# Loads in another order, a second x1 buffer, norms copied on chip, ACT copies and smaller parts in a two-layer graph kernel

## The diff under test

1. SP's order in an attention step: adjL of the next step first (after `s_expL`), then adjU's window (after `s_qk_used`), then adjU's lower half (after `s_expB`), then the x pair, then norms to read back (now in even steps, of the pair four steps back), then the store of x1.
2. x1 has two places by the step's parity, with a semaphore each; `attend` waits for the store of two steps back. All stores are on SP's queue; the last two stand behind the loads of the mean's first four tiles.
3. The norms of the last pair of tiles are all copied on chip (`norms_beside` twice, eight small copies each), none read back.
4. `points_high` (16 operations) moves from POOL to ACT, between the casts of the first chain. `point_roots` is split into `norm_roots` and `product_roots`; in the last batch `norm_roots` stands ahead of the last `product_out`.
5. VectorE's small operations of the first batch are split further (`points_series` in two, `points_factor` into kept, length, conformal and scale) and stand in front of the third and fourth score chunk, some after `tiles_out`.
6. POOL computes the mask's factor in `far_part` itself, and writes the pushed-out block by memset instead of a copy; the tiles `factor` and `pushed` go.

Cut to its core:

```diff
 # SP
             def x1_store(s):
 
                 sp.wait_ge(s_csq, s.n + 1)
-                sp.dma_start(x1_halves[s.tile(HALFWAY)], x1[:, :, :]).then_inc(s_x1_out, 16)
+                sp.dma_start(x1_halves[s.tile(HALFWAY)], x1[:, s.par]).then_inc(s_x1_out[s.par], 16)
             def norms_back(m, stored):
 
-                sp.wait_ge(s_x1_out, 16 * stored)
+                for half in range(2):
+                    sp.wait_ge(s_x1_out[half], 16 * stored)
 ...
                     if is_step(s, HT - 1):
                         sp.wait_ge(s_expL, HT - 1)
                         mean_adj(0, first_adj[0], d_adj[0])
-                    if not is_step(s, HT - 1):
+                    else:
+                        wait(sp, s_expL, s.n)
+                        sp.dma_start(adjL[:, nxt.par], adj_t[nxt.tile(HALFWAY)]).then_inc(s_adjL[nxt.par], 16)
                         sp.wait_ge(s_qk_used, (HC + 1) * s.n + HC)
                         sp.dma_start(adjU[:, HALF:N], adj_t[nxt.tile(HALFWAY) + HT][:, HALF:N]).then_inc(s_window, 16)
-                        wait(sp, s_expL, s.n)
-                        sp.dma_start(adjL[:, nxt.par], adj_t[nxt.tile(HALFWAY)]).then_inc(s_adjL[nxt.par], 16)
-                    if after(s, 1):
-                        x1_store(s.plus(-2))
-                    x_pair(s)
-                    if not is_step(s, HT - 1):
                         sp.wait_ge(s_expB, s.n + 1)
                         sp.sem_inc(s_sync_seen, 1)
                         sp.dma_start(adjU[:, 0:HALF], adj_t[nxt.tile(HALFWAY) + HT][:, 0:HALF]).then_inc(s_beside, 16)
-                    if s.par == 1 and after(s, 1) and not is_step(s, HT - 1):
-                        norms_back(s.plus(-3).m, s.n - 1)
+                    x_pair(s)
+                    if s.par == 0 and after(s, 3):
+                        norms_back(s.plus(-4).m, s.plus(-4).m + 1)
+                    if after(s, 1):
+                        x1_store(s.plus(-2))
                 steps(sp, step)
                 sp.wait_ge(s_expB, HT)
                 sp.wait_ge(s_qk_used, (HC + 1) * (HT - 1) + HC)
                 mean_adj(1, first_adj[1], d_adj_1)
-                norms_back(PAIRS - 2, HT - 2)
+                norms_back(PAIRS - 2, PAIRS - 1)
                 sp.wait_ge(s_expL, HT)
                 mean_adj(2, first_adj[2], d_adj[1])
-                sp.wait_ge(s_x1_last[0], 16)
-                for a in range(0, QD, 2):
-                    norms_of(PAIRS - 1, a, s_norms[1])
                 sp.wait_ge(s_qk, (HC + 1) * HT)
                 mean_adj(3, first_adj[3], d_adj_3)
-                sp.wait_ge(s_x1_last[1], 16)
+                x1_store(step_at(HT - 2))
+                x1_store(step_at(HT - 1))
+                for half in range(2):
+                    sp.wait_ge(s_x1_out[half], 16 * PAIRS)
 # POOL: points_high leaves, and
-                    pool.tensor_scalar(factor[:, :], same[:, s.par, :], 1.0 - FAR, FAR, ALU.mult, ALU.add)
-                    pool.drain()
                     wait(pool, s_maxL, s.n)
                     always(pool)
-                    pool.tensor_tensor(far_part[:, :], adjL_t[:, s.par, low, :], factor[:, :], ALU.mult)
+                    pool.tensor_scalar(far_part[:, :], same[:, s.par, :], 1.0 - FAR, FAR, ALU.mult, ALU.add)
                     pool.drain()
-                    pool.tensor_copy(adjL_t[:, s.par, low, :], pushed[:, :]).then_inc(s_pushed, 1)
+                    pool.tensor_tensor(far_part[:, :], adjL_t[:, s.par, low, :], far_part[:, :], ALU.mult)
+                    pool.drain()
+                    pool.memset(adjL_t[:, s.par, low, :], PUSHED_OUT).then_inc(s_pushed, 1)
 # ACT
-            def point_roots(batch):
+            def norm_roots(batch):
                 c = BATCH_COLS[batch]
-                act.wait_ge(s_msq, (2 * BATCH_END[batch]))
                 act.activation(quarters(roots[:, 0])[c], norms_slots[..., 0][c], ACT.Sqrt, bias=ln_eps[:, 0:1])
                 act.activation(quarters(roots[:, 1])[c], norms_slots[..., 1][c], ACT.Sqrt)
+
+            def product_roots(batch):
+                c = BATCH_COLS[batch]
+                act.wait_ge(s_msq, 2 * BATCH_END[batch])
                 act.activation(quarters(roots[:, 2])[c], msq_slots[c], ACT.Sqrt).then_inc(s_fa, 1)
+
+            def points_high(m):
+
+                for u in range(QD):
+                    t = u * PAIRS + m
+                    act.activation(X_hi[:, t, 0:D], product[:, t, 0:D], ACT.Copy, scale=v[8][:, t:t + 1]).then_inc(s_hi, 1)
 ...
-                point_roots(1)
+                product_roots(1)
                 adj_high(3)
                 point_logs(1)
                 adj_high(4)
                 adj_high(5)
                 point_tanh(1)
-                for n in range(6, FIRST):
+                adj_high(6)
+                act.wait_ge(s_scale, 2)
+                points_high(4)
+                adj_high(7)
+                points_high(5)
+                adj_high(8)
+                points_high(6)
+                points_high(7)
+                for n in range(9, FIRST):
                     adj_high(n)
                     if n > 12:
                         mean_out(n - 13, (n - 13) % 2)
 ...
-                    for n, function_of in enumerate((point_roots, point_logs, point_tanh)):
-                        if is_step(s, HT - 6 + n):
-                            if n == 0:
-                                act.wait_ge(s_norms[0], 16 * QD * BATCH_END[0])
-                            function_of(0)
+                    if is_step(s, HT - 6):
+                        act.wait_ge(s_norms[0], 16 * QD * BATCH_END[0])
+                        norm_roots(0)
+                        product_roots(0)
+                    if is_step(s, HT - 5):
+                        point_logs(0)
+                    if is_step(s, HT - 4):
+                        point_tanh(0)
                     if last_step:
                         product_out(s.plus(-3))
 ...
                 cent_squares(step_at(HT - 1))
-                x1_store(step_at(HT - 1))
                 cent_copy(step_at(HT - 1), 0)
                 adj_high(2)
                 product_out(step_at(HT - 3))
                 product_out(step_at(HT - 2), 6)
+                act.wait_ge(s_norms[1], 16 * QD * (PAIRS - 1 - BATCH_END[0]))
+                act.wait_ge(s_beside_norms, 2)
+                norm_roots(1)
                 product_out(step_at(HT - 1), 0)
-                act.wait_ge(s_norms[1], 16 * (QD * (PAIRS - BATCH_END[0]) - QD // 2))
-                act.wait_ge(s_beside_norms, 1)
                 mean_part()
             with act.Else():
 # VectorE
 ...
-                wait(dve, s_x1_out, 16 * s.n if stored is None else 16 * stored)
-                if stored is not None:
-                    dve.wait_ge(s_x1_last[0], 16)
+                wait(dve, s_x1_out[s.par], 16 * s.m)
 ...
-                tt(v6, v3, v3, ALU.mult)
 ...
-                dve.scalar_tensor_tensor(out=v7, in0=v7, scalar=1.0, in1=v3, op0=ALU.add, op1=ALU.mult)
+                if first:
+                    tt(v6, v3, v3, ALU.mult)
+                    dve.drain()
+                    ts(v7, v6, 1.0 / 13, None, ALU.mult)
+                    dve.drain()
+                    dve.scalar_tensor_tensor(out=v7, in0=v7, scalar=1.0 / 11, in1=v6, op0=ALU.add, op1=ALU.mult)
+                    dve.drain()
+                if last:
+                    for c in (9, 7, 5, 3):
+                        dve.scalar_tensor_tensor(out=v7, in0=v7, scalar=1.0 / c, in1=v6, op0=ALU.add, op1=ALU.mult)
+                        dve.drain()
+                    dve.scalar_tensor_tensor(out=v7, in0=v7, scalar=1.0, in1=v3, op0=ALU.add, op1=ALU.mult)
 ...
 # scores_upper
-                        if c == 2 and between is not None:
-                            between()
+                        if c >= 2 and between is not None:
+                            between(c)
 ...
+                def early_points(s, c):
+
+                    if is_step(s, HT - 5) and c == 2:
+                        points_norms(0)
+                    if is_step(s, HT - 5) and c == 3:
+                        points_series(0, last=False)
+                    if is_step(s, HT - 4) and c == 2:
+                        points_series(0, first=False)
+                    if is_step(s, HT - 4) and c == 3:
+                        points_ratio(0)
+                    if is_step(s, HT - 4) and c == HC:
+                        points_argument(0)
+                    if is_step(s, HT - 3) and c == 2:
+                        points_kept(0)
+                        points_length(0)
+                    if is_step(s, HT - 3) and c == 3:
+                        points_conformal(0)
+                    if is_step(s, HT - 3) and c == HC:
+                        points_scale(0)
+                    if is_step(s, HT - 2) and c == 2:
+                        points_edge(0)
 ...
-                def norms_beside():
-
```

(11 more changed lines are left out.)

94 lines of the change are left out of this document (39 added, 55 removed).

## What the kernel has to compute

```python
h = relu(layernorm(x))                           # layer 0: attention over graphs
q, k, v = h @ Wq.T + bq, h @ Wk.T + bk, h @ Wv.T + bv
a = where(mask, q @ k.T * scale, 0)              # mask: same graph; rows 0 to 2047 in 32 graphs, the others in one
scores = (a + adj + adj) * where(mask, 1, -1e6)
x = x + (softmax(scores) * mask) @ v

h = relu(layernorm(x))                           # layer 1: hyperbolic graph layer
mx = h @ W                                       # mobius_matvec: norms, artanh, tanh per row
X = tan_k(|mx| / |h| * artan_k(|h|)) * mx / |mx|
gamma = max(2 / (1 - sum(X * X)), 1e-15)
two_mean = (adj @ (gamma * X)) / clamp_abs(adj @ (gamma - 1))
alpha = sum(adj, -1)                             # mean, scalar multiple, log, relu, exp
x = x + expmap0(relu(logmap0(mobius_scalar_mul(alpha, half_mean(two_mean)))))
```

## The kernel as it stood

| | before |
|---|---|
| median of 3 runs, us | 827.8 (822.64 to 828.32) |
| profiled execution, us | 827.69 |
| span of its instructions, us | 825.4 |
| TensorE busy | 751.5 us, 91% |
| VectorE busy | 641.6 us, 78% |
| ACT busy | 475.3 us, 58% |
| POOL busy | 112.0 us, 14% |
| DMA moved | 157.26 MB, mean 191 GB/s |
| chain that ended last | PE 62%, DVE 16%, DMA 8%, ACT 5% |

### Profiler output for the unedited kernel

One profiled execution on the slowest core, in us unless ns is written; L12 is line 12 of the kernel. 1 busy time (PEld: TensorE's weight loads), 2 busy tenths in 40 slices (PEclk: granted clock), 3 DMA queues, 4 the chain that ended last, 5 costly groups with the idle time before them and its releaser, 6 DMA issues.

```text
span 825.4 us, 14748 instructions
## 1 busy us (share of the span) xinstructions
PE 751.5 (91%) x4989; PEld 690.2 (84%) x4996; DVE 641.6 (78%) x1231; ACT 475.3 (58%) x860; POOL 112.0 (14%) x228
## 2 busy tenths in 40 slices
PE   4999979999999998989596899999999999999980
PEld 4888767788888887867586799999999999999980
DVE  6768577777777777778578698888888888888874
ACT  2444276777777787757352465544555555545853
POOL 0000112211111221158022000000000000000080
PEclk9999989999999999999798989999999999999996
DMA  5115186877766876767912869999888898899641
GB/s 141 52 52 230 48 326 236 280 261 283 294 237 237 262 271 227 262 223 173 225 38 47 195 140 191 206 215 194 192 191 189 191 192 191 190 198 190 142 150 59
DMA packets 53288, 157.26 MB, mean 191 GB/s; under 512 B 8944, under 2 KB 30704, under 8 KB 47088
## 3 DMA queue, kind: packets, MB, share of 16 engines
q1 hardware_dynamic: 52688, 156.07, 69.9%
q10 hardware_dynamic: 544, 0.53, 0.2%
HBM read 148.16 MB, written 8.42 MB: 190 GB/s over the span
## 4 chain that ended last, share of the span: by engine, by line
PE 62%; DVE 16%; DMA 8%; ACT 5%; issue 4%; DVEq 3%; SPq 1%; ACTq 0%
PE bank L686 47%; PE bank L832 7%; DMA adjU<-in_adj 4%; DVE least L1695 4%; DVE adjT_lo L1501 3%; PE bank L752 2%; PE bank L818 2%; DMA x_scratch<-x 2%; ACT adjT_hi L1019 2%; DVE least L1682 1%; DMA adjL<-in_adj 1%; DVE bank L1493 1%; PE bank L678 1%; DVE X_lo L1481 1%; DVE turned L1493 1%
## 5 line engine op out<-in xcount | busy, mean ns | idle before, releaser
L686 PE MATMUL bank<-X_hi,adjT_hi 128*128 128x258 f32 x1024 | 293.1, 286 | 16.7 <-DVE adjT_lo L1501 16.6
L686 PE MATMUL bank<-X_lo,adjT_hi 128*128 128x258 f32 x1024 | 291.9, 285 | 0.0
L686 PE MATMUL bank<-X_hi,adjT_lo 128*128 128x258 f32 x1024 | 291.5, 285 | 0.0
L686 PEld LDWEIGHTS bank<-X_hi,adjT_hi 128*128 128x128 f32 x1024 | 195.6, 191 | 19.9 <-DVE adjT_lo L1501 16.1
L686 PEld LDWEIGHTS bank<-X_lo,adjT_hi 128*128 128x128 f32 x1024 | 196.0, 191 | 0.0
L686 PEld LDWEIGHTS bank<-X_hi,adjT_lo 128*128 128x128 f32 x1024 | 195.8, 191 | 0.0
L832 PE MATMUL bank<-values,probT 128*128 128x256 f32 x512 | 120.9, 380 | 1.4 <-ACT probT L1130 1.4
L1019 ACT CAST adjT_hi<-turned 128x1024 fp32r<-128x1024 f32 x64 | 67.1, 1048 | 78.9 <-PE bank L686 63.2
L1019 ACT CAST adjT_hi<-bank 128x1024 fp32r<-128x1024 f32 x64 | 64.8, 1013 | 73.1 <-PE bank L686 50.2
L832 PEld LDWEIGHTS bank<-values,probT 128*128 128x128 f32 x512 | 93.0, 189 | 14.6 <-ACT probT L1130 2.6
L1501 DVE TENSOR_TENSOR adjT_lo<-bank,adjT_hi 128x1024 fp32r<-128x1024 f32 x64 | 77.5, 1210 | 21.3 <-ACT adjT_hi L1019 21.1
(11 more groups left out here) (191 smaller groups left out, 1133.0 us busy)
## 6 DMA issues: line engine op xcount, KB each, us to landing
adjL<-in_adj SPq DMA_DIRECT2D x120, 512.0 KB, 8.6
adjU<-in_adj SPq DMA_DIRECT2D x32, 1024.0 KB, 6.2
adjL<-in_adj SPq DMA_DIRECT2D x16, 2048.0 KB, 10.4
xin<-in_x SPq DMA_DIRECT2D x8, 512.0 KB, 4.0
xt<-in_x SPq DMA_DIRECT2D x16, 256.0 KB, 4.1
adj<-in_adj SPq DMA_DIRECT2D x8, 512.0 KB, 9.2
x_all<-x_scratch SPq DMA_DIRECT2D x16, 256.0 KB, 10.7
out_x<-res SPq DMA_DIRECT2D x8, 512.0 KB, 3.3
```

The source lines that it names most:

```text
L686: last = pe.matmul(dst, a[i][a_cols], b[j][b_cols], start=(k_first and n == 0), stop=(k_last and n == 2))
```

## Measured

The kernel now needs 3.0% less time.

The changed kernel takes **802.03 us** (median of 4, 801.29 to 802.35) against 827.62 us of the kernel before beside it (median of 4): ratio **0.9702, 95% interval 0.9664 to 0.9741**. The profiled execution spans 800.4 us.

What follows compares the result with a forecast made beforehand. TensorE was taken as nearly full in the attention, with VectorE and ACT pacing the first chain, then SP's queue. 825.4 - 16.2 - 0.7 = 808.5, plus 2.3 gave 810.8, say 811 us; range 803 to 819.

Steps and rivals of the forecast that it cites:

- rival A: Attention loads: adjU's window lands late behind adjL and stalls each step; 821 us (chance 0.10) or 837 us (0.05).
- C: Whole kernel: more gain than forecast, no new stalls and a less loaded queue; 808 us, or 804 with a low run; chance 0.10.
- step 1: Attention loads reordered: VectorE's wait for adjU's lower half goes, and TensorE gains 2.6 us, bounds 0 and 2.6.
- step 2: First batch's points in more parts: stall and half clock at 324.11 go, 4.05 us; later steps give 3.19 + 1.7 - 1.8.
- 0.9 us of stall: Points of steps 12 and 13: parts longer than their slots leave about this stall at each of the next two steps.
- the terms 9.7 and 8.4: Last own block: TensorE 9.7 us earlier, POOL's block only 8.4, so TensorE waits about a microsecond more for POOL.
- the queue: SP's queue before the second batch's points: the mean's third tile lands at 398.1, so points_norms(1) starts 16.2 us earlier.
- The bound of 18 us: Start of points_norms(1): the most ACT's path would allow, 17.4 us plus about 1.3 for the clock; lower bound 15.
- step 3: Last attend: with x1 in two places its 9.05 us wait goes, and the last centred tile comes 17.4 us earlier.
- Step 4: Last norms by copies: eight more on VectorE, 1.38 us, hidden where it would wait for loads, adding nothing.
- Step 5: X_hi of the second batch on ACT: 0.7 us won up to the tenth chunk's turn; nothing to 1.5 us possible.

Runs made afterwards that it cites:

- lower_late: Changed kernel with the store of x1 and the x pair ahead of adjU's lower half again, as before: 812.16 us, ratio to before 0.9816.
- late_and_old: Changed kernel with x1's store and the x pair ahead of adjU's lower half, and the first batch's points in their old parts: 815.85 us, 0.9877.
- high_pool: Changed kernel with X_hi of the second batch (16 copies) on POOL again instead of ACT: 806.03 us, and 807.30 us when run once more.
- own_first: Changed kernel with POOL's last five of 16 pieces behind the masking of the last own block instead of ahead: 802.38 us, 0.9707.
- mean1_early: Changed kernel with the mean's second tile loaded right behind the first, ahead of the store of step 13: 804.84 us, 0.9738.
- x1_wait: Changed kernel with step 14's x1 store on ACT's queue again and the last attend waiting for it: 810.53 us, 0.9795.

## Afterwards

### Why the prediction was right or wrong

**Right: direction and places.** The waits went and came as said: none for adjU, none for x1, a chain that begins with the third tile's landing, and no wait for the window. That landed late, as rival A had it (9.7 us after its issue, 5.2 before), but still before it was asked for. The steady part moved rigidly. The times beside these signs were all too late: the own block at 377.59 instead of 382, the last centred transposes at 383.25 instead of 388 to 390, the steady part from 452 instead of 460. Of the rivals C points the right way (no new stalls), but with 808, or 804 for a low run, it still stops short.

**Wrong: step 1, the size of the loads' order.** This is the step that failed: I took TensorE's waits in the rows of its matmuls as the whole price, 2.6 us with bounds 0 and 2.6. The order is worth 9.6 us alone and 9.7 undone, 7.4 of it in the loop, 0.60 us in each step from 5 to 12. More of the loss stands in the rows of the weight loads. Waits of before from 175 to 301 us:

```profile
PE bank L686 <- DVE mx L1658: 2.0, 5, 0.6
PEld bank L686 <- DVE mx L1658: 4.2, 5, 1.0
PEld bank L837 <- ACT probT L1130: 1.2, 3, 0.5
```

Over these seven steps the loop lost 7 x 0.60 = 4.2 us, twice what the matmuls' row shows. The weight loads' rows come nearer, 4.2 and 1.2 us, but do not give the price to a tenth either: in lower_late they show 4.8 and 1.2 where the same seven steps lost 4.5. "Nearly full, 123.93 of 126" misled in the same way: the same 126 us now hold 21 matmuls and 4.2 us of weight loads more (104.53 to 108.71). The Trainium skill ("Perfetto Trace Analysis", Identifying the Most-Contended Engine) says that the matmuls' busy share is no good measure of how close a kernel is to its limit, and wants the FLOPs done against the peak and the busy share of the weight loads instead; the trace agrees, with 83% for the weight loads before and 86% after where the matmuls show 98 and 100.

**Wrong: step 2 took what belonged to both.** To the points I gave 2.35 + 1.7 + 3.19 + 1.7 - 1.8 = 7.1 us; undone, they cost 2.6, and 3.7 where the loads are late. late_and_old shows why: step 2 named the wait for adjU beside the series at step 13, but booked the whole stall to the points, and each of the two long stalls needed the late load in the same step. Steps 1 and 2 together, forecast at 9.7 us, cost 13.3 when both are undone (815.85 for 802.51). Of the 0.9 us of stall that I left at two steps, 0.49 came at one and none over 0.3 at the other. POOL's wait grew by 1.34 us where the terms 9.7 and 8.4 give 1.3, and that was luck: TensorE came 15.0 us sooner and the scale, which POOL's pieces follow, 13.6.

**What follows from it: the queue.** The third tile's landing did hold the chain, but the queue starts behind the store of step 13, which follows TensorE. That store went out at 367.60 instead of 382.27, 14.7 us sooner where I took 9.0; the landing came 15.1 us sooner (392.01 for 407.1). Behind the landing 2.55 us were left to `points_norms(1)` instead of 9.9, much as laid out, so that it came 22.4 us sooner instead of 16.2. The mechanism was right, its input too small. The bound of 18 us rested on the same sum (its terms, 17.4 and about 1.3, make 18.7).

**Right: step 3**, as a wait of some 9 us that was not hidden: 8.0 us when put back. **Step 4** (norms copied, free) held in the changed kernel only because VectorE would else have waited for the own block behind POOL: beside POOL the eight copies take 2.70 us, and own_first shows that they hold the last attend once the own block comes sooner.

**Step 5, too small:** 0.7 us forecast, 1.8 in the traces. The copies cost 0.41 to 0.43 us each (1.70 for 4, 3.30 for 8), close to the row (0.44) that was taken. The laid-out turn of the tenth chunk, 17.6 us after the scale, came 16.5 after it. Two terms were off. VectorE waits only 0.20 us longer for ACT's casts than in high_pool, where the forecast gave them 0.8 of the 1.5 us. And three small operations right behind the scale, beside POOL too when it made X_hi, now take 0.6 us where they take 1.1 in high_pool; they had no term. 1.5 + 0.5 - 0.2 gives the 1.8.

**The sum** in the trace: 8.7 us between steps 2 and 15 (forecast 2.6 + 4.05 - 0.9 = 5.75), 12.1 to 13.2 up to `points_norms(1)` (forecast 16.2 - 5.75 = 10.45), 2.05 to the steady part (0.7); the rest is the start, 0.8 to 1.6 us, and the end, 0.6 and -0.1 in the two traces, which no part of the change explains. Undone one by one the parts cost 9.7 + 2.6 + 8.0 + 3.5 to 4.8 us, which is 23.8 to 25.1 of 23.3 to 25.6: they add up within the spread. Not tried apart: the second place of x1 in the loop, the copied norms, the split roots and POOL's mask operations.

### What to carry to other kernels

Read what TensorE loses from the number of its matmuls per window (641 against 662 here) and from its weight loads, not from the matmuls' busy share or waits alone. Where two late things meet in the same step, a stall is not the property of either: price them by the step's period without each. When loads share one queue with stores that others wait for, every move of a load moves those stores too; write down who waits for each before moving it.

### What the runs showed of the hardware

- The granted clock was lower after the 2.34 us stall of late_and_old (0.69, so part of that stretch ran at 1.2 GHz) and after the 3.19 us stall of before (0.61), but not after its twin of 3.20 us in late_and_old (1.00) nor after the 2.02 us wait of the changed kernel (1.00). The length of a gap alone did not decide it.
- Operations of VectorE took longer while POOL worked: eight copies of norms 2.70 us instead of 1.38, four X_lo 2.37 instead of 1.63.
- A store of x1 (258 KB) took 3.4 us to land when the loads before it were in (367.60 in the changed kernel), and 10.8 us (mean1_early, from SP's queue) and 12.3 us (x1_wait, from ACT's) behind 2 MB of loads or more.
